# Counting the edges once instead of twice, and turning h0 one step earlier, in a four-layer graph network kernel

### What does this kernel compute?

```python
def _L2_gnn_ref(x, lin_w, lin_b, weight, w_ih, w_hh, b_ih, b_hh, edge_index):
    h = x @ lin_w.T + lin_b                                 # h0
    for i in range(3):
        m = h @ weight[i]
        agg = jax.ops.segment_sum(m[src], dst, num_segments=n_nodes)
        h = gru_cell(agg, h, w_ih, w_hh, b_ih, b_hh)        # r, z: sigmoid; n: tanh
    return h

def _L3_gnn_ref(x, edge_index, weight):
    msgs = x[src]
    agg_sum = jax.ops.segment_sum(msgs, dst, num_segments=n_nodes)
    counts = jax.ops.segment_sum(ones(25000), dst, num_segments=n_nodes)
    agg_mean = agg_sum / jnp.maximum(counts, 1.0)[:, None]
    return jnp.concatenate([x, agg_mean], axis=-1) @ weight
```

### Which lines change?

There are two parts.

The first part drops the `ranks` histogram. The inverse counts are now computed from the `nodes` histogram (`clipped`, `inverse`, 98 rows), stored to a DRAM list `inv_dst`, loaded in `mean1` as `inv_all`, put as a third value in the tail of each node row, and carried to `mean3` through `xh` and the SBUF buffer `tails`. In the histogram loop DVE made three one-hot matrices per column and GpSimd one (`nodes.hot_high`). Now GpSimd makes `nodes.hot_high` for every fourth column and DVE for the other three; DVE also makes `nodes.hot_low`. The one-hot buffers are 8 deep instead of 4.

The second part, in `gate0`, turns h0 of item k and copies it to `ht` one step earlier: two steps before the step of its products instead of one.

```diff
                 if (t := item_at(1)) and t.has:
                     wait(pe, n2_done, t.m)
                     gate(ps_ni, 2, t, ni_made, False, True)
-                if initial and (t := item_at(0)):
+                if initial and (t := item_at(-1)):
                     wait(pe, h0_loaded[t.slot4], 16 * (t.u4 + 1))
                     wait(pe, ht_made, t.n)
...
-                if initial and (t := item_at(0)):
+                if initial and (t := item_at(-1)):
                     wait(act, h0_turned, t.n + 1)
                     wait(act, h_done, t.n - 3)
                     nc.scalar.activation(ht[:, t.slot4, :], ps_in[:, :], ACT.Copy).then_inc(ht_made, 1)
...
-                    nc.scalar.activation(g["node_f"][:, t.tile, :], x[:, t.slot4, :, 1], ACT.Copy
+                    nc.scalar.activation(g["tails"][:, t.tile, :, :], x[:, t.slot4, :, 1:3], ACT.Copy
...
-                            res[:, t.slot4, j, :], ps_a[t.m % 2][:, j * D:(j + 1) * D], g["inv_n"][:, t.tile, j:j + 1],
+                            res[:, t.slot4, j, :], ps_a[t.m % 2][:, j * D:(j + 1) * D], g["tails"][:, t.tile, j, 1:2],
...
-                        dve.wait_ge(tail_set, 3)
-                    nc.vector.tensor_copy(xh[:, t.n % 8, :, D:D + 2], tails[:, t.n, :, :]).then_inc(id_done, 1)
+                        dve.wait_ge(inv_loaded, 16)
+                        nc.vector.tensor_copy(tails[:, :, :, 2], inv_all[:, :, :]).then_inc(tail_set, 1)
+                        dve.wait_ge(tail_set, 4)
+                    nc.vector.tensor_copy(xh[:, t.n % 8, :, D:D + 3], tails[:, t.n, :, :]).then_inc(id_done, 1)
...
             act.dma_start(pos_all[:, :, :], whole_list(g["pos"])).then_inc(pos_loaded, 16)
+            act.dma_start(inv_all[:, :, :], whole_list(g["inv_dst"])).then_inc(inv_loaded, 16)
...
-    HOT_BUFFERS = 4
+    HOT_BUFFERS = 8
...
-        pe.wait_ge(self.high_done, c + 1)
+        if c % 4:
+            pe.wait_ge(self.high_done, c - c // 4)
+        else:
+            pe.wait_ge(self.high_done_pool, c // 4 + 1)
         pe.wait_ge(self.low_done, c + 1)
...
         link(vector.tensor_scalar(self.has[:, :], self.count[:, :], 1.0, None, ALU.min))
+        link(vector.tensor_scalar(self.clipped[:, :], self.count[:, :], 1.0, None, ALU.max))
+        vector.reciprocal(self.inverse[:, :], self.clipped[:, :]).then_inc(self.lists_made, 1)
...
+            sp.dma_start(g["inv_dst"].rearrange("(r w) -> r w", w=SUPER), nodes.inverse[:, :]).then_inc(stored, 16)
...
-            for c in range(ECOLS):
-                nodes.high_hot(pool, nc.gpsimd, c, digits)
+            for c in range(0, ECOLS, 4):
+                nodes.high_hot(pool, nc.gpsimd, c, digits, nodes.high_done_pool)
...
             for c in range(ECOLS):
                 nodes.count_column(pe, c)
-                ranks.count_column(pe, c)
...
-            link(vector.tensor_copy(rank_i[:, :], flat_rank))
-            ranks.split(vector, link, rank_i[:, :])
...
             for c in range(ECOLS):
                 nodes.low_hot(dve, vector, c, digits)
-                ranks.high_hot(dve, vector, c, digits)
-                ranks.low_hot(dve, vector, c, digits)
+                if c % 4:
+                    nodes.high_hot(dve, vector, c, digits, nodes.high_done)
...
-            ranks.invert_counts(dve, link)
-            dve.wait_ge(turned, 3)
-            vector.tensor_copy(g["inv_n"][:, :, :].rearrange("p s j -> p j s"),
-                               ps_turn[:, :].rearrange("p (j s) -> p j s", j=J)[:, :, 0:HT])
```

More of the change, by code:

```diff
@@ L639, in _ @@
             nc.vector.tensor_tensor(wx[:, :], w[:, :], g["ident"][:, :], ALU.add).then_inc(w_made, 1)
-            nc.vector.tensor_copy(node_at[:, :, :], g["node_f"][:, :, :]).then_inc(ids_made, 1)
+            nc.vector.tensor_copy(node_at[:, :, :], g["tails"][:, :, :, 0]).then_inc(ids_made, 1)
             def step(edges_at, item_at):
@@ L704, in back_mean_pass @@
         res = f.sb("res", [P, 2, J, D])
-        ids, tails = f.sb("ids", [P, NT, J]), f.sb("tails", [P, NT, J, 2])
+        ids, tails = f.sb("ids", [P, NT, J]), f.sb("tails", [P, NT, J, 3])
         xh = f.sb("xh", [P, 8, J, XH])
@@ L713, in back_mean_pass @@
         h_stored = f.sems("h_stored", 8)
+        inv_loaded = f.sem("inv_loaded")
+        inv_all = f.sb("inv_all", [P, NT, J])
         pos_all = f.sb("pos_all", [P, NT, J], I32)
@@ L1585, in __init__ @@
             f.sem(f"{name}_{s}") for s in ("split_done", "high_done", "low_done", "counted"))
+        self.high_done_pool = f.sem(f"{name}_high_done_pool")
         (self.count, self.cum, self.has, self.last_e, self.moved, self.picked, self.clipped) = (
@@ L1591, in __init__ @@
             f.sem(f"{name}_{s}") for s in ("cum_done", "off_made", "lists_made"))
-        self.turned = f.sb(f"{name}_turned", [P, SUPER])
+        self.inverse = f.sb(f"{name}_inverse", [rows, SUPER])
     def split(self, vector, link, ids):
@@ L1598, in split, with high_hot @@
         vector.tensor_copy(self.low[:, :], self.low_i[:, :]).then_inc(self.split_done, 1)
-    def high_hot(self, engine, ops, c, digits):
+    def high_hot(self, engine, ops, c, digits, done):
         if c >= self.HOT_BUFFERS:
@@ L1603, in high_hot @@
         ops.tensor_scalar(self.hot_high[:, c % self.HOT_BUFFERS, :], digits[:, 0:2 * self.rows],
-                          self.high[:, c:c + 1], None, ALU.is_equal).then_inc(self.high_done, 1)
+                          self.high[:, c:c + 1], None, ALU.is_equal).then_inc(done, 1)
     def low_hot(self, engine, ops, c, digits):
@@ L1621, in count_column @@
         last.then_inc(self.counted, 1)
[L1623 to L1631, removed]
     def make_pointers(self, dve, link, ones, spare, rows_ahead):
@@ L1668, in prepare @@
         rank_t, first_t = f.sb("rank_t", [P, rows, 2]), f.sb("first_t", [P, ECOLS])
-        rank_i = f.sb("rank_i", [P, ECOLS], I32)
         rank_off = f.sb("rank_off", [rows, 1])
@@ L1674, in prepare @@
         digits_f, digits = f.sb("digits_f", [P, DIGIT]), f.sb("digits", [P, DIGIT], BF16)
-        nodes, ranks = Histogram(f, "nodes", NT), Histogram(f, "ranks", HT)
+        nodes = Histogram(f, "nodes", NT)
         has_cum, has_at, none_at, gap, has_gap = (
@@ L1708, in _ @@
             sp.dma_start(g["cut_dst"].rearrange("(r w) -> r w", w=width), cut[:, :]).then_inc(stored, 16)
-            sp.wait_ge(nodes.lists_made, 1)
+            sp.wait_ge(nodes.lists_made, 2)
+            sp.dma_start(g["inv_dst"].rearrange("(r w) -> r w", w=SUPER), nodes.inverse[:, :]).then_inc(stored, 16)
             sp.dma_start(g["ptr_dst"].rearrange("(r w) -> r w", w=SUPER), nodes.ptr_i[:, :]).then_inc(stored, 16)
@@ L1712, in _ @@
             sp.dma_start(g["pos"].rearrange("(r w) -> r w", w=SUPER), pos_i[:, :]).then_inc(stored, 16)
-            sp.wait_ge(stored, 16 * (J + 4))
+            sp.wait_ge(stored, 16 * (J + 5))
         @block.scalar
@@ L1754, in _ @@
                              start=True, stop=True).then_inc(nodes.off_made, 1)
[L1755 to L1759, removed]
             pe.wait_ge(has_done, 1)
@@ L1805, in _ @@
             vector.tensor_tensor(g["in_window"][:, :], flat_rank, first_t[:, :], ALU.subtract)
-            link(vector.tensor_copy(rank_i[:, :], flat_rank))
-            ranks.split(vector, link, rank_i[:, :])
             dve.wait_ge(nodes.split_done, 2)
-            dve.wait_ge(ranks.split_done, 2)
             dve.wait_ge(digits_done, 1)
@@ L2021, in build @@
     g["ptr_dst"], g["pos"] = dram("ptr_dst", [NP], I32), dram("pos", [NP], I32)
+    g["inv_dst"] = dram("inv_dst", [NP])
     g["hp"] = dram("hp", [NP, WIDE])
@@ L2030, in build @@
         g["by_pos"] = ctx.enter_context(nc.sbuf_tensor("by_pos", [P, ET, J], I32))
-        g["inv_n"] = ctx.enter_context(nc.sbuf_tensor("inv_n", [P, HT, J], F32))
         g["src_at"] = ctx.enter_context(nc.sbuf_tensor("src_at", [P, ECOLS // 2, 2], I32))
@@ L2043, in build @@
         back_mean_pass(nc, "mean1", g, g["x_a"], g["wl_t"])
-        g["node_f"] = ctx.enter_context(nc.sbuf_tensor("node_f", [P, NT, J], F32))
+        g["tails"] = ctx.enter_context(nc.sbuf_tensor("tails", [P, NT, J, 2], F32))
         g["by_rank"] = ctx.enter_context(nc.sbuf_tensor("by_rank", [P, EP + P], F32))
```

### What did one profiled run look like?

How to read it: one execution, slowest core, us unless ns; L and a number is a source line. 1 busy time by engine, 2 the same in 40 slices (tenths; PEclk the granted TensorE clock), 3 DMA queues, 4 the chain that set the end, 5 groups by cost and what they waited for, 6 DMA issues and landing times. The chain is left out here.

```text
span 6030.6 us, 77616 instructions
## 1 busy us (share of the span) xinstructions
PE 4467.9 (74%) x17376; PEld 2661.6 (44%) x17376; DVE 4287.9 (71%) x14121; ACT 2700.8 (45%) x6189; POOL 3806.4 (63%) x3479
## 2 busy tenths in 40 slices
PE   9699969999999455556775777767995679744473
PEld 3366635555555233335553443334443334343363
DVE  9588869999999544449895864468667889743353
ACT  0244436666666111038884443334443446532253
POOL 8677668888887788856777620067006642277777
PEclk9799979999999777779998999999997889866686
DMA  5233323333332344448885653356544444422232
GB/s 192 57 93 92 85 73 92 92 92 92 92 92 78 73 62 62 62 88 246 247 246 161 174 134 100 94 148 186 145 136 124 131 124 133 118 82 76 76 111 73
DMA packets 698051, 698.30 MB, mean 116 GB/s; under 512 B 120866, under 2 KB 509034, under 8 KB 697466
## 3 DMA queue, kind: packets, MB, share of 16 engines
q1 hardware_dynamic: 348362, 289.41, 18.2%
q0 software_dynamic: 117504, 209.42, 14.2%
q10 hardware_dynamic: 231728, 194.52, 9.7%
HBM read 380.11 MB, written 312.92 MB: 115 GB/s over the span
## 5 line engine op out<-in xcount | busy, mean ns | idle before, releaser
L401 PE MATMUL gate_bank<-gate_ht,gate_whh 128*128 128x512 f32 x1764 | 865.5, 615 | 1.8 <-ACT gate_ht L538 1.8
L268 POOL DMA_INDIRECT gate_rows<-h_a,by_pos x200 | 218.4, 1092 | 489.1 <-POOLq L117 428.2
L401 PEld LDWEIGHTS gate_bank<-gate_ht,gate_whh 128*128 128x128 f32 x1764 | 341.2, 201 | 375.2 <-issue 373.2
L769 POOL DMA_INDIRECT xh<-mean_xh,mean_pos_all x392 | 376.4, 960 | 204.5 <-issue 126.7
L397 PE MATMUL gate_bank<-by_rank,gate_win 128*128 128x512 f32 x882 | 440.0, 598 | 85.8 <-issue 85.8
L1921 PE MATMUL back_ps_sums<-back_same,back_rows 128*128 128x512 f32 x400 | 287.4, 886 | 288.5 <-DMA back_rows<-x_a,back_idx 288.4
L151 POOL DMA_INDIRECT ffn_rows<-att_sums,ffn_idx x392 | 424.2, 1082 | 115.0 <-issue 105.8
L596 POOL DMA_INDIRECT out<-mean_y,mean_node_at x392 | 381.4, 973 | 119.4 <-issue 118.2
L1384 PE MATMUL ffn_ps_f<-ffn_hg,ffn_f 128*128 128x512 f32 x784 | 398.0, 610 | 15.4 <-ACT ffn_hg L1533 2.0
L1348 PE MATMUL ffn_ps_h<-ffn_f1c,ffn_x1t 128*128 128x512 f32 x784 | 404.5, 598 | 6.3 <-DVE ffn_hs L1492 5.4
L519 ACT ACTIVATE gate_z<-gate_bank,gate_b_rz 128x512 f32<-128x512 f32 x294 | 201.4, 685 | 395.5 <-PE gate_bank L401 258.5
(11 more groups left out here) (275 smaller groups left out, 12742.3 us busy)
## 6 DMA issues: line engine op xcount, KB each, us to landing
back<-blank ACTq DMA_DIRECT2D x99, 264.0 KB, 4.5
mean_rows<-back SPq DMA_DIRECT2D x98, 264.0 KB
hp<-mean_xh SPq DMA_DIRECT2D x98, 264.0 KB
gate_x<-xh SPq DMA_DIRECT2D x98, 264.0 KB, 3.3
ffn_x<-in_x_in SPq DMA_DIRECT2D x98, 256.0 KB, 3.2
ffn_xr<-in_x_in SPq DMA_DIRECT2D x98, 256.0 KB
x_a<-ffn_y ACTq DMA_DIRECT2D x98, 256.0 KB
mean_x<-x_a SPq DMA_DIRECT2D x98, 256.0 KB
```

The source lines that it names most:

```text
L401: last = nc.tensor.matmul(bank_[:, :], whh[:, c * D:(c + 1) * D], ht[:, t.slot4, :], start=not inputs, stop=True)
L769: nc.gpsimd.indirect_dma_start(out=g["xh"][:, :], out_offset=bass.IndirectOffsetOnAxis(ap=pos_all[:, t.n, j:j + 1], axis=0), in_=xh[:, t.n ...
```

### How long did it take before?

| what | value |
|---|---|
| median of 3 runs | 6033.16 us (6031.68 to 6038.46) |
| the profiled execution | 6032.59 us, span 6030.6 us |
| busy share of PE, DVE, ACT, POOL | 74%, 71%, 45%, 63% |
| `prepare`: histogram loop on PE, first to last matmul | 17.2 to 166.8 us |
| `prepare`: first load of the next phase issued | 188.5 us |
| `prepare`: inverse counts of `ranks` on DVE (L1627 to L1819) | 171.97 to about 179 us |
| load of `pos_all` in `mean1`, issue to landing | 15.8 us, issued at 2651.2; first used at 2691.7 |
| `gate0`, 3660 to 3760 us: PE busy, granted clock | 78.34 us, 1.00 |
| `gate1`, 4260 to 4360 us: PE busy, granted clock | 100.00 us, 1.00 |
| `gate1` into `gate2`, 4460 to 4560 us: PE busy, granted clock | 78.42 us, 0.86 |

### What happened to the run time?

The edit saved 3.1% of the run time.

The changed kernel takes 5852.67 us (median of 8 runs, 5847.1 to 5858.23) against 6039.13 us for the kernel before (8 runs, 6031.68 to 6048.26). The ratio is 0.9692, with a 95% interval of 0.9681 to 0.9702, so the change saves 186 us, between about 180 and 193.

A forecast was written before the change was run, and what follows sets the result against it. It took GpSimd's comparisons to bound the histogram loop, and TensorE's wait for ScalarE's h0 copy to lengthen gate0's second-half steps. 6033 - 71 - 4 - 84 + 6 = 5880 us, range 5850 to 5920 us.

The forecast's parts named there:

- four terms: Changes summed onto 6033 us: -71 histogram loop, -4 around it, -84 gate0, +6 for clock.
- The counting loop is paced by GpSimd, and DVE becomes the pace: Histogram loop: GpSimd's 200 comparisons of 773 ns set about 150 us; with only 50, about 39 us, DVE sets the pace.
- 200 columns in 78 us, 71 us less, and 4 us less around the loop: Prepare: 1.45 us per four columns, 73 us, 78 with semaphore waits; dropped copies, transposes and rank split about 4 us less.
- TensorE stands for ScalarE's copy in each of 48 steps: Second half of gate0: TensorE waits for ScalarE's h0 copy behind tanh; turned earlier, steps fall from 8.01 to 6.26 us.
- 1.75 us a step, 84 us: Second half of gate0: TensorE's stand from 3707.03 to ScalarE's copy at 3708.68 goes, 48 x 1.75 = 84 us.
- 6 us given back because a fuller TensorE is granted less clock: gate0 or gate1: TensorE at 100% may get less clock, as 0.86 after gate1's full stretch suggests; 6 us taken off.
- In the rest of the first half nothing was gained: First half of gate0: the edge sums set the pace, so no gain there.
- The added load is free, since it lands long before its first use: mean1: the added load lands well before its first use, since the one before took 15.8 us of 40 us.
- The strongest way to a slower kernel, the clock drawn down through the round and what follows: gate0 and three phases behind: clock falls to about 0.8, adding some 180 us, ending near 6060 us; slower 0.01.

### Why was the prediction right, and where its terms were off?

The changed kernel saves 186 us (ratio 0.9692), and two independent causes make nearly all of it: 102 us in the first gated round, where TensorE no longer stands behind ScalarE's copy of h0, and 79 us in the preparing phase, where GpSimd no longer paces the counting loop. With the early turn alone the kernel took 5940.5 us and that round 616.5 us instead of 718.8; with the single histogram alone it took 5966.0 us and the preparing phase 110.0 us instead of 188.5. The prediction was 5880 us, 153 us less than the 6033 us known then, with a range of 5850 to 5920. The time of 5852.7 us lies in it by less than 3 us: the mechanism was right in both stages, but three of its four terms were too cautious by 4, 18 and 6 us, and only the 5 us of the added load stood against them. The kernel before, too, took 6039 us in the later runs, 6 us above the figure that the forecast started from. That the time is still in the range is in part luck. Point by point:

- *The counting loop is paced by GpSimd, and DVE becomes the pace.* Right. With one histogram but all 200 high one-hots still on GpSimd, the loop took 145.5 us instead of 149.6, and the kernel, early turn included, 5932.8 us: dropping the second histogram saves only 4 us of the loop by itself, since the work that it takes away lay on engines that waited for GpSimd at 0.75 us a column. Moving three quarters of GpSimd's comparisons to DVE is what brings the loop to 74.7 us. The dropped histogram is what leaves room for them there: the old loop's first columns, before the four buffers were full, took DVE 0.55 us for its three comparisons, and three more of 0.18 us in every four columns would make 4 x 0.55 + 3 x 0.18 = 2.74 us, or 137 us for 200 columns. That is an estimate; moving the comparisons with both histograms kept was not tried.
- *200 columns in 78 us, 71 us less, and 4 us less around the loop.* The loop fell by 75 us, the rest of the phase by 3.7. The forecast took the distance between the starts of two DVE comparisons (0.22 us and an estimate of 0.19), not their listed durations of 0.30 to 0.45 us, which overlap. That gave 1.45 us for four columns, where 1.49 was measured, so of the 5 us added for semaphore waits 2 were needed. They are no waits for buffers, though: TensorE had been done with each buffer for about 1.5 us or more when DVE came to it. With GpSimd idle the distances are 0.19 and 0.18 us, about 1.3 us for four columns or 65 us for the loop; the rest comes from longer distances while GpSimd works (see the last section). The 3.7 us around the loop are close to the 4 forecast. The loop before, with the same code, took 149.6, 150.4 and 154.0 us in three profiles, so single microseconds of this phase mean little.
- *TensorE stands for ScalarE's copy in each of 48 steps.* Right. With the copy moved ahead of tanh and nothing else changed, the step fell by 1.0 us and the round by 53 us; with the turn one step earlier the wait was gone, and TensorE had no idle time left in this half.
- *1.75 us a step, 84 us.* This term was too small, and it is the main miss: the step fell by 1.98 us, from 8.01 to 6.03, some 95 us over 48 steps. The forecast read the idle time of the matmul row. That row hides part of the stand, because a matmul's end is modelled in the profile and not observed. The row of the weight load in the kernel before has nearly all of it:

```profile
3708.75 0.30 PEld L397 LDWEIGHTS gate_bank<-by_rank,gate_win 128*128 128x128 f32 x2 [1.95 <-issue]
```

  The Trainium skill, "TensorE: Matmul & The Clock Gate", table at its head, says that TensorE pulls weight loads ahead of matmuls in flight. The trace agrees: in the kernel after, the next product's weight load starts at 3604.63 us, while the four matmuls that turn h0 run from 3604.30 to 3604.90.
- *6 us given back because a fuller TensorE is granted less clock.* This did not happen. TensorE was busy for 100% of the second half of the round, and the granted clock stayed at 1.00, the 2.4 GHz level, from 3460 to 3760 us. The forecast had taken the 0.86 between the second and the third round for the price of a full stretch. It is a drop to the 1.2 GHz level around the change of rounds, and the kernel before has the same one behind gate0, where TensorE was busy for only 77% of the preceding 85 us. The rows of the kernel after and of the kernel before (window, then PE, PEld, DVE, ACT, POOL, granted clock, DMA share, GB/s) have the same length, with gate1's first loads at 3770.0 and 3950.3 us:

```profile
3763.70:3791.00 27.30, 10.34 (x32) 7.32 (x33) 7.41 (x18) 0.60 (x1) 15.67 (x16) 0.50 0.37 111
3943.10:3970.40 27.30, 9.82 (x32) 7.26 (x33) 8.23 (x19) 0.60 (x1) 14.85 (x16) 0.50 0.39 119
```

  The same drop comes with and without a full stretch ahead of it, so the forecast's reason for this term falls. The round after it, gate1, took 577 us against 579 before.
- *The rest of gate0.* About 7 of its 102 us lie outside the 48 steps counted: 2.4 us from the first load to the first tanh; 1.9 us in one more step of the long kind ahead of the 48 (8.03 us before, 6.08 after); and the rest in a few steps of the kernel before that were longer than 8.01 us, and in a shorter last step. The longest, 9.71 us, fell together with 3.4 us at the 1.2 GHz level (granted clock 0.50 from 3854.4 to 3857.8 us), in which four matmuls took 3.53 us instead of 1.88; in the kernel with the single histogram alone there is no such drop there, and no such step, and its round took 717.0 us. In the rest of the first half nothing was gained, as forecast.
- *The added load is free, since it lands long before its first use.* Wrong, by about 5 us. It did land in time, but its issue held ScalarE for 14.31 us, and ScalarE's first copy came 14.9 us after the phase's first load was issued instead of 9.9. Issued on the same queue a few tiles later, the same load took ScalarE 0.38 us, and the phase 580.1 us instead of 583.3; in kernels without it the phase takes 578 to 579.5 us, and in the three others that issue it early 584.1 to 584.3.
- *The strongest way to a slower kernel, the clock drawn down through the round and what follows.* Nothing of it is seen: the three phases behind the round took 577.4, 727.6 and 775.5 us against 579.4, 727.1 and 773.8.

The summed differences of the phases leave one entry that the change does not explain: the attention phase was 6.3 us shorter in the profiled execution. Its code is untouched, and in eight profiled kernels with the same code in it, it took between 592.8 and 605.5 us, in no order that follows the change. It is counted as scatter.

### What carries over to other kernels?

When an engine waits for a copy that is the last operation of another engine's step, look at what stands ahead of the copy in that engine's order: feeding the pipeline one step earlier, where a spare buffer exists, takes the whole wait away, and moving the copy up takes part of it (here 53 of 102 us). When a loop has one engine with no idle time, taking work off the others gains nothing until that engine's own work is moved; then ask whether the engine that receives it has been relieved enough. For the size of a stand on TensorE read the weight load's idle time too (here 1.95 us, against 1.75 in the matmul's row and 1.98 gained). For the pace of an engine read how far apart its instructions start, since listed durations can overlap and so hide a wait: DVE's rows showed no idle time in the old loop, though its starts were 0.75 us a column apart and had been 0.55 us apart in the first columns. A drop of the clock is laid to a full stretch only after looking whether it also follows a stretch that is not full. For a new load ask not only when it lands but also what its issue does to the engine that issues it.

### What did the runs show of the hardware?

- The issue of a second load of 12,544 pieces of 16 bytes, right behind another of the same shape on ScalarE's queue, took 14.31 us (13.57 to 14.67 in three other kernels), about as long as the first load takes to land (15.9 us). Issued 17 us behind the first, which had landed by then, it took 0.38 us. The reading that the queue had no room for the descriptors until the first load had drained fits both numbers; it was not measured by itself.
- A comparison is far dearer on GpSimd than on DVE. The same 196-wide one took GpSimd 0.75 us from start to start, back to back, and DVE 0.18 us. Half of the columns would keep GpSimd busy for 100 x 0.75 = 75 us, as long as the whole loop takes now, so by this estimate it can take little more than it has.
- DVE's comparisons follow each other more slowly while GpSimd works. For the same pair, a 196-wide comparison and the 256-wide one behind it, the starts in the kernel after are 0.17 to 0.18 us apart in all 42 cases from 20 to 85 us in which GpSimd is idle; in the 43 in which GpSimd works throughout, the mean is 0.25 us, and in 22 of them it is more than that, up to 0.32 us. Here GpSimd works from 51.15 to 52.08 us, and DVE's starts at 51.40 and 51.72 are 0.32 us apart:

```profile
51.15 0.93 POOL L1609 TENSOR_SCALAR prepare_nodes_hot_high<-prepare_digits,prepare_nodes_high 128x196 bf16<-128x196 bf16 x1 [0.37 <-PE prepare_nodes_ps_hist L1626]
51.20 0.28 DVE L1615 TENSOR_SCALAR prepare_nodes_hot_low<-prepare_digits,prepare_nodes_low 128x256 bf16<-128x256 bf16 x1
51.40 0.39 DVE L1609 TENSOR_SCALAR prepare_nodes_hot_high<-prepare_digits,prepare_nodes_high 128x196 bf16<-128x196 bf16 x1
51.72 0.51 DVE L1615 TENSOR_SCALAR prepare_nodes_hot_low<-prepare_digits,prepare_nodes_low 128x256 bf16<-128x256 bf16 x2
```

  What the two engines contend for, no run here separates. The Trainium skill, "SBUF — State Buffer", section "Who interferes with whom", says that DVE in its two-port modes and GpSimd share one port pair, which one of them holds for a whole instruction while the other fully blocks. A full block does not show in this trace: in the loop before, DVE finished three comparisons in each 0.75 us in which GpSimd made one without a pause. Whether these comparisons ran in a two-port mode no run here shows.
- TensorE ran at 100% busy for 290 us (3470 to 3760 us) with a granted clock of 1.00 throughout.
